# Block attention with queries and keys in three bfloat16 parts, and a gate from tanh

**Trace summary.** The page is one execution under the profiler, slowest core; times in us unless marked ns, Lnnn a source line. Parts: engine busy times, 40 slices in busy tenths (PEclk is TensorE's granted clock), DMA queues, the critical chain, the costliest instruction groups (busy, mean ns, idle before and its releaser), DMA issues. The chain is left out here.

```text
span 1203.4 us, 21454 instructions
## 1 busy us (share of the span) xinstructions
PE 952.6 (79%) x6296; PEld 676.3 (56%) x6296; DVE 804.8 (67%) x3761; ACT 600.6 (50%) x1267; POOL 407.9 (34%) x512
## 2 busy tenths in 40 slices
PE   3478895699413689999999989999999994698970
PEld 2356564488311456666666656666666662557860
DVE  2989967343455658879787786987969772563342
ACT  2354552178302336666656655666666662125760
POOL 1444424352650211133250422513325034136144
PEclk9788988799755579999999999999999997589995
DMA  7900000539520000000000000000000000516854
GB/s 251 278 1 1 2 1 27 179 120 308 159 68 1 1 1 1 1 1 2 2 1 2 2 4 1 2 2 1 2 1 2 1 1 1 158 46 236 298 180 134
DMA packets 70650, 74.55 MB, mean 62 GB/s; under 512 B 6905, under 2 KB 66434, under 8 KB 70530
## 3 DMA queue, kind: packets, MB, share of 16 engines
q1 hardware_dynamic: 64386, 56.33, 14.5%
q0 software_dynamic: 6144, 16.79, 4.4%
HBM read 38.23 MB, written 34.87 MB: 61 GB/s over the span
## 5 line engine op out<-in xcount | busy, mean ns | idle before, releaser
L1822 DVE TENSOR_REDUCE b_negmax<-b_bank 128x1 f32<-128x384 f32 (+3 forms) x384 | 225.6, 590 | 95.3 <-PE b_bank L1496 93.9
L1693 ACT ACTIVATE b_PT<-b_bank 128x512 f32<-128x512 f32 x320 | 190.7, 598 | 156.6 <-PE b_bank L1529 152.9
L1494 PE MATMUL b_bank<-b_KT,b_QT 128*128 128x128 f32 (+3 forms) x512 | 189.3, 414 | 17.6 <-DVE b_negmax L1822 12.9
L1525 PE MATMUL b_bank<-b_QT,b_KT 128*128 128x512 f32 (+3 forms) x512 | 153.1, 360 | 0.3 <-ACT b_PT L1693 0.3
L1494 PEld LDWEIGHTS b_bank<-b_KT,b_QT 128*128 128x128 f32 x512 | 91.0, 196 | 81.6 <-DVE b_negmax L1822 44.7
L1929 POOL TENSOR_TENSOR b_rot<-b_rotA,b_rotB 128x256 f32<-128x256 f32 x32 | 23.3, 730 | 319.1 <-DVE b_rotB L1749 319.1
L507 DVE COPY f_w_now<-f_w 128x512 f32 x124 | 54.2, 437 | 86.0 <-PE a_bank L355 38.2
L1477 PE MATMUL b_bank<-b_identr,b_rows 128*128 128x128 f32 x512 | 94.2, 309 | 14.4 <-ACT b_QT L1663 7.6
L1949 POOL TENSOR_TENSOR b_rms<-b_ms,minus_half 128x16 f32<-128x16 f32 x32 | 92.2, 2902 | 21.5 <-DVE b_ms L1877 21.5
L1496 PE MATMUL b_bank<-b_identb,b_tri 128*128 128x128 bf16 (+1 forms) x384 | 96.5, 251 | 0.0
L1477 PEld LDWEIGHTS b_bank<-b_identr,b_rows 128*128 128x128 f32 x512 | 74.8, 206 | 32.6 <-issue 11.1
(11 more groups left out here) (274 smaller groups left out, 2101.7 us busy)
## 6 DMA issues: line engine op xcount, KB each, us to landing
f_xs<-sorted_x SPq DMA_DIRECT2D x28, 512.0 KB, 7.3
sorted_y<-f_xs SPq DMA_DIRECT2D x28, 512.0 KB, 7.7
sorted_x<-zeros SPq DMA_DIRECT2D x14, 512.0 KB, 6.0
f_w<-in_L_ffn_Wrt_up_dram SPq DMA_DIRECT2D x32, 128.0 KB, 2.8
f_w<-in_L_ffn_Wrt_down_dram SPq DMA_DIRECT2D x32, 128.0 KB, 2.8
x<-ttn_a_hidden_states_dram SPq DMA_DIRECT2D x4, 512.0 KB, 6.0
out_dram<-x SPq DMA_DIRECT2D x4, 512.0 KB, 4.6
f_xs<-sorted_x SPq DMA_DIRECT2D x4, 384.0 KB, 9.3
```

What stands on the lines that cost most here:

```text
L1494: pe.matmul(o[:, k, :], QT[:, p, i * P:wd], KT[:, 2 * p + a, 0:wd], start=(k == 0), stop=True, skip_group_check=True)
L1525: pe.matmul(o, K[:, 2 * q + a, j * P:(j + 1) * P], Q[:, q, j * P:T], start=(len(at) == 1), stop=True, skip_group_check=True)
L1693: act.activation(PT[:, r0:r0 + len(heads), c0:c0 + wd], bank[:, sbank[(N2 * p + n) % 2], 0:wd * len(heads)].rearrange("p (h w) -> p h w", ...
L1822: dve.tensor_reduce(negmax[:, p % 2, i, heads[0]:heads[0] + len(heads)], bank[:, rbank[n % 2], 0:wd * len(heads)].rearrange("p (h w) -> p ...
```

**Old kernel.**

| | before |
|---|---|
| time, median of 3 | 1202.43 us (1196.23 to 1203.11) |
| profiled execution, time and span | 1205.18 us, 1203.4 us |
| granted TensorE clock, mean | 0.885 |
| TensorE busy | 952.6 us, 79% |
| VectorE busy | 804.8 us, 67% |
| ScalarE busy | 600.6 us, 50% |
| GpSimd busy | 407.9 us, 34% |

**Reference program.**

```python
q, k = (_rope(q), _rope(k))
kmean = k.reshape(B, NC, C, H, D).mean(axis=2)
gate = jnp.einsum('bshd,bnhd->bhsn', q, kmean)
...
_, topk_idx = jax.lax.top_k(gate, TOPK)
...
scores = jnp.einsum('bshd,bthd->bhst', q, k) * scale
scores = jnp.where(allowed, scores, NEG)
p = jax.nn.softmax(scores, axis=-1)
o = jnp.einsum('bhst,bthd->bshd', p, v)
g = (hidden_states @ Wg1.T @ Wg2.T).reshape(B, S, H, D)
rms = jax.lax.rsqrt(jnp.mean(o * o, axis=-1, keepdims=True) + EPS)
o = o * rms * o_norm_weight * jax.nn.sigmoid(g)
return o.reshape(B, S, H * D) @ Wo.T
```

**Patch.** Each query and key now is three bfloat16 parts (high, middle, low). Keys hold the three parts three times in a row (h m l, h m l, h m l), queries each part three times (h h h, m m m, l l l), in three blocks of 32 partitions, so one product over the partitions holds the nine part products. A head now fills 128 rows of `rows` and is turned by itself by a bfloat16 transpose; eight fill one PSUM bank. QT has a plane per head and not per pair, so that the row of the maxima is copied to both heads of a pair. VectorE splits into a small tile `third`; GpSimd spreads it into `rows`. Zero and one fills of KT go away. The gate's sigmoid was exp(-g), plus one on GpSimd, reciprocal on VectorE; it is now tanh(g/2) on ScalarE plus one on GpSimd, and the half is put into the output weights.

```diff
-            QTs = sb(ctx, "b_QT", [P, 2, NPR, T], F32R)
-            KTs = sb(ctx, "b_KT", [P, 2, HH, T], F32R)
+            QTs = sb(ctx, "b_QT", [P, 2, HH, T], BF16)
+            KTs = sb(ctx, "b_KT", [P, 2, HH, T], BF16)
-            rows = sb(ctx, "b_rows", [P, 2 * HH, HR], F32R)
+            rows = sb(ctx, "b_rows", [P, 2 * HH, P], BF16)
+            third = sb(ctx, "b_third", [P, 2 * HH, BLK], BF16)
+            rest = sb(ctx, "b_rest", [P, 2 * HH, HDB])
...
                     act.activation(WoT[:, :, :], bank[:, 3, :].rearrange("p (c o) -> p c o", c=DC),
-                                   ACT.Copy, scale=wcol[:, 0:1])
+                                   ACT.Copy, scale=whalf[:, 0:1])
...
-                    pool.memset(KTs[HR:P, :, 0:HH:2, :].bitcast(F32), 0.0).then_inc(s_g3, 1)
+                    pool.memset(rows[:, :, :], 0.0).then_inc(s_g3, 1)
...
-                    dve.memset(KTs[0:HR, :, 1:HH:2, :].bitcast(F32), 0.0)
...
-                    dve.memset(KTs[HR + MROW:HR + MROW + 2, :, 0:HH:2, :].bitcast(F32), 1.0)
...
-            OG = [32, 34]
-            RECIP = [37, 43, 45, 46]
+            OG = [37, 39]
+            GATE = [43, 44, 45, 46]
...
-            PROOT = [20, 25, 27, 29]
+            PROOT = [19, 22, 28, 33]
...
                     if f == 0:
-                        pe.wait_ge(s_cp, t + 1)
+                        pe.wait_ge(s_ck, t + 1)
...
-                    for k in range(4):
-                        hd = 8 * f + 2 * k
-                        mm = pe.matmul(T1[:, k * P:(k + 1) * P],
-                                       rows[:, hd:hd + 2, :].rearrange("p h r -> p (h r)"), identr[:, :],
-                                       start=True, stop=True)
+                    for k in range(8):
+                        mm = pe.transpose(turned[:, k * P:(k + 1) * P], rows[:, 8 * f + k, :], identb[:, :])
...
-                        pe.matmul(o[:, k, :], QT[:, p, i * P:wd], KT[:, 2 * p + a, 0:wd], start=(k == 0), stop=True,
+                        pe.matmul(o[:, k, :], QT[:, 2 * p + a, i * P:wd], KT[:, 2 * p + a, 0:wd], start=(k == 0), stop=True,
...
-                        mm = pe.matmul(o[:, i * P:(i + 1) * P], mrow[:, i, :, :].rearrange("p a r -> p (a r)"),
-                                       identr[:, :], start=True, stop=True)
+                        mm = pe.matmul(o[:, i * P:(i + 1) * P], mrow[:, i, :], identb[:, :],
+                                       start=True, stop=True)
...
-                    act.activation(sign[:, i, :], T0[:, 3 * P:4 * P], ACT.Exp, scale=-1.0).then_inc(s_ga, 1)
+                    act.activation(sign[:, i, :], T0[:, 3 * P:4 * P], ACT.Tanh, scale=0.5).then_inc(s_ga, 1)
...
-                    for a in range(2):
-                        r = slice(HR * a, HR * (a + 1))
-                        cp = act.activation(KTn[r, 8 * f + a:8 * f + 7 + a:2, i * P:(i + 1) * P],
-                                            T1[r, :].rearrange("p (k t) -> p k t", k=4), ACT.Copy)
-                    cp.then_inc(s_tk, 1)
+                    act.activation(KTn[:, 8 * f:8 * f + 8, i * P:(i + 1) * P],
+                                   turned.rearrange("p (k t) -> p k t", k=8), ACT.Copy).then_inc(s_tk, 1)
...
-                    act.activation((QT if p >= 0 else QTn)[r, p % NPR, :], o[r, :], ACT.Copy).then_inc(s_mts, 1)
+                    act.activation((QT if p >= 0 else QTn)[r, q:q + 2, :], o[r, None, :].broadcast_to([4, 2, T]),
+                                   ACT.Copy).then_inc(s_mts, 1)
...
-                        dve.wait_ge(s_tq, t * 4 - 2)
-                    for lo, hi in ((HH, 2 * HH), (0, HH)):
-                        if above(t) and lo == 0:
-                            dve.wait_ge(s_tq, t * 4)
-                        sp = dve.tensor_copy(rows[:, HH - lo:2 * HH - lo, 0:HDB], rot[:, lo:hi, :])
-                    link(sp)
-                    for lo, hi in ((HH, 2 * HH), (0, HH)):
-                        sp = dve.tensor_tensor(rows[:, HH - lo:2 * HH - lo, 3 * HDB:4 * HDB], rot[:, lo:hi, :],
-                                               rows[:, HH - lo:2 * HH - lo, 0:HDB], ALU.subtract)
-                    sp.then_inc(s_lo, 1)
+                        dve.wait_ge(s_cp, t)
+                    hi, mid, lo = (third[:, :, HDB * k:HDB * (k + 1)] for k in range(3))
+                    link(dve.tensor_copy(hi, rot[:, :, :]))
+                    link(dve.tensor_tensor(rest[:, :, :], rot[:, :, :], hi, ALU.subtract))
+                    link(dve.tensor_copy(mid, rest[:, :, :]))
+                    dve.tensor_tensor(lo, rest[:, :, :], mid, ALU.subtract).then_inc(s_lo, 1)
...
-                        dve.reciprocal(gate[:, k, :], sigs[:, half, k, :]).then_inc(s_gate, 1)
...
-                    if (i := due(w, u, PONE)) is not None:
-                        pool.wait_ge(s_ga, w.qm * NT + (i + 1))
-                        pool.tensor_tensor(sign[:, i, :], sign[:, i, :], unit[:, 0:1].broadcast_to([P, P]),
-                                           ALU.add).then_inc(s_one, 1)
...
+                        if above(t):
+                            pool.wait_ge(s_tq, t * 4)
...
-                        pool.tensor_copy(rows[:, 0:HH, HDB:2 * HDB], rows[:, 0:HH, lo])
-                        pool.tensor_copy(rows[:, 0:HH, 2 * HDB:3 * HDB], rows[:, 0:HH, hi])
-                        pool.tensor_copy(rows[:, HH:2 * HH, HDB:2 * HDB], rows[:, HH:2 * HH, hi])
-                        pool.tensor_copy(rows[:, HH:2 * HH, 2 * HDB:3 * HDB], rows[:, HH:2 * HH, lo]).then_inc(s_cp, 1)
+                        pool.tensor_copy(rows[:, 0:HH, 0:MROW].rearrange("p h (k r) -> p h k r", k=3)[:, :, :, 0:3 * HDB],
+                                         third[:, HH:2 * HH, None, 0:3 * HDB].broadcast_to([P, HH, 3, 3 * HDB])).then_inc(s_ck, 1)
+                        for k in range(3):
+                            cp = pool.tensor_copy(rows[:, HH:2 * HH, BLK * k:BLK * k + 3 * HDB].rearrange("p h (j e) -> p h j e", j=3),
+                                                  third[:, 0:HH, None, HDB * k:HDB * (k + 1)].broadcast_to([P, HH, 3, HDB]))
+                        cp.then_inc(s_cp, 1)
+                    if w.score and u in GATE:
+                        k = GATE.index(u)
+                        if k == 0:
+                            pool.wait_ge(s_ga, w.qm * NT)
+                            if w.finish:
+                                pool.wait_ge(s_og, w.qf + 1)
+                        pool.tensor_tensor(gate[:, k, :], sigs[:, half, k, :], unit[:, 0:1].broadcast_to([P, P]),
+                                           ALU.add).then_inc(s_gate, 1)
```

More of the change, by code:

```diff
@@ L1126, in block_attention @@
           NPR = HH // 2
-          HR = P // 2
-          MROW = 4 * HDB
+          BLK = 32
+          MROW = 3 * BLK
           SROW = MROW + 4
@@ L1167, in block_attention @@
             find = sb(ctx, "b_find", [P, HH, 8])
-            identr = sb(ctx, "b_identr", [P, P], F32R)
             tick = sb(ctx, "b_tick", [P, 1])
@@ L1172, in block_attention @@
             negmax = sb(ctx, "b_negmax", [P, 2, NT, 2])
-            mrow = sb(ctx, "b_mrow", [P, NT, 2, HR], F32R)
+            mrow = sb(ctx, "b_mrow", [P, NT, P], BF16)
             PT = sb(ctx, "b_PT", [P, RING, PTW])
@@ L1190, in block_attention @@
             (s_var, s_rstd, s_h, s_hT, s_hTs,
-             s_qkv, s_rp, s_vh, s_ga, s_one, s_rot, s_lo, s_cp, s_qt, s_km, s_gt, s_gm, s_top, s_sel, s_tq, s_tqs, s_tk,
+             s_qkv, s_rp, s_vh, s_ga, s_rot, s_lo, s_ck, s_cp, s_qt, s_km, s_gt, s_gm, s_top, s_sel, s_tq, s_tqs, s_tk,
              s_s1, s_mx, s_mr, s_mt, s_mts, s_s2, s_e2, s_pv, s_ot, s_ott, s_on,
@@ L1198, in block_attention @@
             rawg2 = PT[:, 4, 0:DC * HDB].rearrange("p (m e) -> p m e", m=DC)
-            wcol = PT[:, 5, 0:1]
+            wcol, whalf = PT[:, 5, 0:1], PT[:, 5, 1:2]
             with nc.Block() as block:
@@ L1235, in _ @@
                     act.activation(Wg2T[:, :], bank[0:HDB, 5, 0:D], ACT.Copy).then_inc(s_c0, 1)
+                    act.activation(whalf[:, :], wcol[:, :], ACT.Copy, scale=0.5).then_inc(s_c0, 1)
                     for n in range(3):
@@ L1238, in _ @@
                                        bank[:, n, :].rearrange("p (c f o) -> p c f o", c=DC, f=2), ACT.Copy)
+                    act.wait_ge(s_c0, 2)
                     act.activation(WoT[:, :, :], bank[:, 3, :].rearrange("p (c o) -> p c o", c=DC),
-                                   ACT.Copy, scale=wcol[:, 0:1])
+                                   ACT.Copy, scale=whalf[:, 0:1])
                     act.wait_ge(s_wT, 2)
@@ L1270, in _ @@
                     pool.wait_ge(s_rstd, 1)
-                    pool.memset(KTs[HR:P, :, 0:HH:2, :].bitcast(F32), 0.0).then_inc(s_g3, 1)
+                    pool.memset(rows[:, :, :], 0.0).then_inc(s_g3, 1)
+                    pool.memset(mrow[:, :, :], 0.0)
+                    pool.memset(unit[:, :], 1.0)
                     pool.wait_ge(s_g3, 1)
```

(52 more changed lines are left out.)

**Predicted.** The prediction took TensorE to pace the stage, with VectorE's maxima second: 1202 - 50 - 8 + 8 + 4 - 14 = 1142 us, stated as 1148 since the maxima may become the limit first; range 1110 to 1186 us.

**Outcome.** Faster: a run takes 1.1% less time than it did.

The changed kernel took 1187.92 us (1182.27 to 1190.39, 4 runs) against 1201.73 us before: ratio 0.989, 95% interval 0.9853 to 0.9926. That is 14 us or 1.1% faster. The profiled execution took 1186.77 us, span 1185.0 us; that is 18.4 us less than the profiled span of the kernel before (1203.4 us), whose profiled execution was slower than its four timed runs, so the two traces show some 5 us more gain than the medians.

What follows compares the result with a forecast made beforehand.

Steps and rivals of the forecast that it cites:

- the smaller term for the preparation: Before the first block: VectorE's two key fills of 6.88 us disappear, some 14 us less.
- I count half, 50 us: TensorE's scoring: bfloat16 weight loads save up to 100 us; many hide under products or waits, so 50 us counted.
- the second limit: Scoring: VectorE's maxima, two banks behind TensorE, limit next, so a cut on TensorE alone pays only in part.
- allowed 6 us for them (1148, not 1142): Scoring: VectorE's maxima may become the limit first, so the forecast was 1148 us where the terms sum to 1142.
- for new waits on ScalarE I charge 4 us: Scoring: new waits on ScalarE, which was said to have room for longer copies, add 4 us.
- the way to a slower kernel, at 1220 to 1254 us: Larger ScalarE and GpSimd copies stand in TensorE's fixed order, loads already hidden; slower by over 1% had chance 0.07.
- The net 8 us from VectorE: VectorE: 32 fewer reciprocals save 30 us, the longer split costs 22 us over 32 tiles; net 8 us less.
- The 8 us for GpSimd's longer copies in the opening: Opening, without scoring: GpSimd's copies of 1152 elements, perhaps 2.6 us, cost about 2 us per tile, 8 us.

**Why the prediction was wrong.**

It forecast 1148 us (1110 to 1186) and the kernel took 1188. The direction held, but by the smaller term for the preparation and not by the main one: the gain was 14 us, not 54.

The main cause of the measured gain is the preparation ahead of the first block: VectorE's two fills of 6.88 us went. With two such fills put back into the changed kernel it took 1198.6 us, ratio 0.9991 (0.9965 to 1.0017) to the kernel before, and its first row maximum came 14.9 us later. That term, 14 us, was about right: the run puts it at 11 to 12. The prediction missed a second effect of the same kind. The first maximum came 19.6 us earlier than in the kernel before, and 4.1 us of that come from VectorE's normalisation of the block's input, 4.93 us against 9.05: its first step lasted as long as GpSimd's fill beside it, which shrank from 6.92 to 3.51 us (read from the traces, not tested alone).

The step that failed is "I count half, 50 us", the time for TensorE's shorter weight loads. The amount was right as work: loads went from 193 to about 100 ns, the record of a 512-column product from 0.48 to 0.38 us, and TensorE's busy time in the scoring from 539 to 486 us. But busy time is not time of the kernel. Scoring runs in eight halves of 16 heads, and in the first seven the next half's heads are made beside it. Only in the last, where no heads are made and TensorE was busy 51.3 of 51.7 us, did it become time: 51.7 to 45.1 us. In the second half TensorE was busy 67.9 of 71.4 us, which I read as TensorE setting the pace; but records are pipelined and contain latency. Followed back through its waits, that half had TensorE for 37.9 us, VectorE for 29.2 and ScalarE for 4.4; in the changed kernel it has 28.9, 36.4 and 6.1, and it lasts 71.3 us where it lasted 71.4, at the same clock. Over the whole scoring TensorE's waits for VectorE's row maxima rose from 12.9 to 37.1 us. The prediction had named those maxima as the second limit and allowed 6 us for them (1148, not 1142). By this reading VectorE took over 7 of the 9 us that TensorE gave up in that half, and ScalarE the other 2; relieving either gives back a part (29 us less work for VectorE 13 us, shorter copies on ScalarE up to 16).

The second failed term is "for new waits on ScalarE I charge 4 us". With only the queries' copies back at 512 columns the changed kernel took 1175.4 us, with only the copy of the maxima 1177.0, with these and the keys' 1171.8: 11 to 16 us less than without (9 to 13 by the ratios to the kernel before). I had the size (at most 0.59 us more per copy; it is 0.43) but took ScalarE, busy 356 of 570 us, for an engine with room. Its copy stands between two turns of TensorE into one PSUM bank, and the maxima's copy stands ahead of it, so TensorE's waits for it rose from 6.2 to 19.5 us. I had named this as the way to a slower kernel, at 1220 to 1254 us; as a mechanism it was real, at a third of that price or less, and part of even that came through the clock (below). The length of such a copy goes by its columns, not by bytes or partitions: 512 columns 0.60 us, 1024 columns of bfloat16 1.02 us, and 1.02 us also on 4 partitions. The Trainium skill, page "ScalarE: Activation LUTs", section "What ACT_TABLE_LOAD costs", gives one element per lane and cycle, 0.833 ns, for fp32 and bf16 alike; the trace agrees, with 1026 - 600 ns over 512 columns, 0.83 ns each.

The net 8 us from VectorE (fewer reciprocals, a longer split) were nothing. In the kernel before, the gate's part alone took VectorE's work in a half from 57.6 to 54.6 us and gave ratio 0.9995: TensorE's part of the half went from 37.9 to 44.3 us in its place. In the changed kernel the longer split (1.44 us of operations per tile against 1.02) and slower small copies use up the rest: 57.4 us per half.

The 8 us for GpSimd's longer copies in the opening did not come. GpSimd's copy of 1152 bfloat16 elements took 1.14 us, not the 2.6 I worked out from 0.29 us for 128; from the first rotation to the first maximum it is 43.7 us after and 45.3 before.

Where the 6.6 us of the last half went is read from the halves, not tested by itself. Between 480 and 975 us the granted clock is 0.97 after and 0.99 before, and halves 4, 6 and 7, at 0.98 where the kernel before had 1.00, are 0.6 to 1.0 us longer, half 5, at 0.92 against 0.96, 3.6 us. The run with the fills put back has the same scoring program; there halves 4 and 7 kept 1.00 and took 72.7 and 72.0 us, as in the kernel before (72.5 and 72.4) and 0.8 to 1.0 us less than in the changed one. In these windows of the changed kernel, each pair is the 6.3 us ahead of such a fall and the 3.4 us of the fall:

```profile
686.00:692.30 6.30, 3.83 (x35) 2.32 (x34) 6.15 (x49) 3.84 (x7) 1.52 (x4) 1.00 0.02 4
692.30:695.70 3.40, 3.23 (x21) 1.42 (x21) 2.08 (x12) 2.73 (x4) 0.00 (x0) 0.50 0.00 0
843.00:849.30 6.30, 3.84 (x35) 2.29 (x34) 6.15 (x48) 3.84 (x7) 1.52 (x4) 1.00 0.01 4
849.30:852.70 3.40, 3.25 (x21) 1.45 (x21) 2.11 (x12) 2.77 (x4) 0.00 (x0) 0.51 0.00 0
873.80:880.10 6.30, 4.60 (x48) 2.83 (x47) 4.32 (x13) 5.11 (x10) 1.07 (x2) 1.00 0.01 3
880.10:883.50 3.40, 3.18 (x16) 2.37 (x15) 1.99 (x6) 1.89 (x3) 2.62 (x5) 0.50 0.00 0
```

Ahead of the first two, TensorE was busy 3.8 of 6.3 us while VectorE worked through 6.15; ahead of the third 4.6, with ScalarE the busiest. Then it ran at half clock, 1.2 GHz. So part of the freed time was waited away and then seems to have cost clock as well; that the waits bring the falls is read from these rows and not tested. It bears on the short copies too. From the first to the last row maximum the mean clock, 0.962 in the changed kernel, 0.978 in the one before and 0.977 to 0.986 with short copies, makes some 43, 25 and 16 to 26 us at half clock. At 0.8 to 1.0 us for each 3.4 us, my estimate is that 4 to 8 of the 11 to 16 us with the short copies are clock. At like clock (half 2, 1.00) all the short copies together gave 1.6 us a half.

My first explanation, that VectorE's pace alone hid TensorE's gain, did not hold either: with 8 of 16 heads left out of VectorE's marking, 27 to 29 us of its work, the kernel before took 1191.4 us and the changed one 1174.7, a distance of 17 us against 14. With that cut and the short copies together the changed kernel took 1158.4 us, about the sum of the two. Why even then most of TensorE's saving is missing from the halves with making is not shown by a run.

**What to carry to other kernels.**

Where several in-order engines hand work to each other within a step, a high busy share doesn't name the engine that sets the pace: find a stretch where it has little to wait for (here the last half) and follow the waits back through a step of the rest before counting saved work as saved time. A copy out of PSUM that frees a bank for the next product belongs to the product's engine, however idle the copying engine is, so a narrower type that doubles the columns of such a copy can give back part of what faster products bring. And look at the preparation: two fills that no longer had to be done were worth most of the gain.

**What the runs showed of the hardware.**

- A load of 128 bfloat16 weight columns is recorded at 97 to 101 ns and one of float32r at 193, and the record of a 512-column product of the second pass shortens from 477 to 379 ns. From the start of such a product to that of the next it is 320 ns before and 216 after at 512 columns, 257 and 162 at 384, 202 and 109 at 256 (medians of halves 2 to 8): 93 to 104 ns less whatever the columns, about the difference of the loads. The Trainium skill, page "TensorE: Matmul & The Clock Gate", section "Weight-path perf modes — Fast Weight Load (FWL) and DoubleRow", says that full 128-column weights load faster, about 2 times, when they aren't FP32; the trace agrees for float32r against bfloat16.
- GpSimd copied 1152 bfloat16 elements in 1.14 us and 384 in 0.55 us, 0.78 ns per element (from their difference), against 0.29 us for 128 elements to float32r before.
- Tanh and exp on ScalarE took one table load of 1.28 us for the whole stage, as exp alone did before.
- A fill of 8192 words on VectorE took 6.88 us on 64 partitions and on 2. A normalisation step of VectorE that takes 0.40 us by itself took 7.09 us beside a GpSimd fill of 6.92 us and 3.68 us beside one of 3.51 us.
